# Weighted sums in three visits of four tiles, statistics between row maxima, and the first key projection one item earlier

## What was changed

In place of six visits of two tiles, the weighted sums of an item are made in three visits of four; tiles 8 to 11 are summed in the next item, and there are six buffers of probabilities instead of four. The slots of scores, values and context transposes are handed out in another order to match, and the maxima of the next item are placed anew between the scores. The second group of context transposes comes after the visit of tiles 4 to 7. The projection of the first block of keys, and its two reads (`high_keys` and `low_keys` of block 0), are moved from the start of an item to the end of the one before. The context statistics, in two buffers now, stand singly between the row maxima instead of in groups, and the variances stand behind the first two maxima.

```diff
-NB = 4
+NB = 6
...
-    stats = sb("stats", [JP, NT, 6])
+    stats = [sb(f"stats{u}", [JP, NT, 6]) for u in range(2)]
...
-    TILE_SLOT = [0, 1, 2, 3, 5, 7, 8, 9, 10, 11, 12, 14]
-    VALUES_SLOT = [4, 6]
-    CTX_SLOT = [13, 15]
-    NO_CTX_SLOT = TILE_SLOT[:11] + [13]
+    TILE_SLOT = [0, 1, 2, 3, 5, 6, 7, 8, 10, 11, 13, 14]
+    VALUES_SLOT = [4, 9]
+    CTX_SLOT = [12, 15]
+    NO_CTX_SLOT = TILE_SLOT[:10] + [12, 13]
...
-    EARLY_TILES, LATE_TILES = range(0, 6), range(6, NT)
+    EARLY_TILES, LATE_TILES = range(0, 7), range(7, NT)
...
         if prepare:
-            project_keys(pe, b + 1, 0, 1 - u, False)
             project_keys(pe, b + 1, 1, 1 - u, False)
         score(pe, b, u, 0, kind)
         if prepare:
             project_keys(pe, b + 1, 2, 1 - u, False)
+        maxima(1)
         score(pe, b, u, 1, kind)
-        maxima(2)
         score(pe, b, u, 2, kind)
+        maxima(1)
         if not first:
-            for n in range(10, NT):
+            for n in range(8, NT):
                 weighted_sum(pe, b - 1, 1 - u, n, "no context" if kind == "last" else "full")
-        maxima(2)
         score(pe, b, u, 3, kind)
         maxima(2)
         if prepare:
             project_values(pe, b + 1, 0, (slot(b, VALUES_SLOT[0]), VALUES_SLOT[0] % 2), False)
+        score(pe, b, u, 4, kind)
+        maxima(3)
+        for n in range(0, 4):
+            weighted_sum(pe, b, u, n, kind)
+        score(pe, b, u, 5, kind)
         maxima(2)
-        score(pe, b, u, 4, kind)
-        for n in range(0, 2):
-            weighted_sum(pe, b, u, n, kind)
+        score(pe, b, u, 6, kind)
+        maxima(2)
+        score(pe, b, u, 7, kind)
         maxima(1)
         if prepare:
             project_values(pe, b + 1, 1, (slot(b, VALUES_SLOT[1]), VALUES_SLOT[1] % 2), False)
         maxima(1)
...
         score(pe, b, u, 8, kind)
-        maxima(2)
+        maxima(3)
         score(pe, b, u, 9, kind)
-        for n in range(6, 8):
-            weighted_sum(pe, b, u, n, kind)
+        if ahead:
+            transpose_ctx(pe, b + 2, u, 0, (slot(b, CTX_SLOT[0]), CTX_SLOT[0] % 2), False)
         maxima(2)
         score(pe, b, u, 10, kind)
+        maxima(2)
+        score(pe, b, u, 11, kind)
         maxima(1)
-        for n in range(8, 10):
+        for n in range(4, 8):
             weighted_sum(pe, b, u, n, kind)
...
-        score(pe, b, u, 11, kind)
-        if kind == "full":
+        if ahead:
             transpose_ctx(pe, b + 2, u, 1, (slot(b, CTX_SLOT[1]), CTX_SLOT[1] % 2), False)
         if prepare:
             turn_maxima(pe, b + 1)
+        if ahead:
+            project_keys(pe, b + 2, 0, u, False)
```

ScalarE's step follows the same order: `high_keys` of block 0 goes from its first place to its last, the second `read_values` from behind exponential 4 to behind exponential 7, and the first `read_ctxT` from behind exponential 10 to behind exponential 9. VectorE's step becomes:

```diff
-        if prepare:
-            low_keys(dve, b + 1, 0, False)
-        if ahead:
+        if late:
             row_statistics(dve, b + 2, u, LATE_TILES)
         if prepare:
             low_keys(dve, b + 1, 1, False)
             low_keys(dve, b + 1, 2, False)
-        if ahead:
-            variances(dve, b + 2, False)
-        if prepare:
-            for i in range(NM):
-                if i == 5 and not first:
-                    read_sums(dve, b - 1, 1 - u)
-                maximum(dve, b + 1, i, False)
-        elif not first:
+        statistics_ahead(EARLY_TILES[0:1])
+        maxima(range(0, 2))
+        if late:
+            variances(dve, b + 2, u, False)
+        maxima(range(2, 4))
+        if not first:
             read_sums(dve, b - 1, 1 - u)
+        statistics_ahead(EARLY_TILES[1:2])
+        maxima(range(4, 14))
+        statistics_ahead(EARLY_TILES[2:3])
+        maxima(range(14, 18))
+        statistics_ahead(EARLY_TILES[3:4])
+        maxima(range(18, NM))
         if prepare:
             join_maxima(dve, b + 1, False)
-        if layer == 0 and more:
-            row_statistics(dve, b + 3, 1 - u, EARLY_TILES[0:3])
-        if prepare:
             maxima_rows(dve, b + 1, 1 - u, first)
-        if layer == 0 and more:
-            row_statistics(dve, b + 3, 1 - u, EARLY_TILES[3:6])
+        statistics_ahead(EARLY_TILES[4:7])
+        if ahead:
+            low_keys(dve, b + 2, 0, False)
```

More of the change, by code:

```diff
@@ L912, in row_statistics, with variances @@
         for n in tiles:
-            nc.vector.bn_stats(stats[:, n, :], raw[u][:, n, :]).then_inc(m["stat"], 1)
-    def variances(dve, q, first):
+            nc.vector.bn_stats(stats[u][:, n, :], raw[u][:, n, :]).then_inc(m["stat"], 1)
+    def variances(dve, q, u, first):
         if not first:
@@ L919, in variances @@
         for n in range(NT):
-            nc.vector.bn_aggr(mv[:, n, :], stats[:, n, :]).then_inc(m["aggr"], 1)
+            nc.vector.bn_aggr(mv[:, n, :], stats[u][:, n, :]).then_inc(m["aggr"], 1)
         dve.wait_ge(m["aggr"], NT * (q + 1))
@@ L1095, in weighted_sum @@
         mm.then_inc(m["summed"], 1)
-    EARLY_TILES, LATE_TILES = range(0, 6), range(6, NT)
+    EARLY_TILES, LATE_TILES = range(0, 7), range(7, NT)
     def tensor_step(pe, b, u, first, kind):
-        prepare = kind != "last"
+        prepare, ahead = kind != "last", kind == "full"
         done = iter(range(NM))
@@ L1133, in tensor_step @@
         maxima(1)
-        score(pe, b, u, 5, kind)
-        for n in range(2, 4):
-            weighted_sum(pe, b, u, n, kind)
-        maxima(2)
[L1138 to L1143, removed]
         score(pe, b, u, 8, kind)
-        maxima(2)
+        maxima(3)
         score(pe, b, u, 9, kind)
-        for n in range(6, 8):
-            weighted_sum(pe, b, u, n, kind)
+        if ahead:
+            transpose_ctx(pe, b + 2, u, 0, (slot(b, CTX_SLOT[0]), CTX_SLOT[0] % 2), False)
         maxima(2)
         score(pe, b, u, 10, kind)
+        maxima(2)
+        score(pe, b, u, 11, kind)
         maxima(1)
-        for n in range(8, 10):
+        for n in range(4, 8):
             weighted_sum(pe, b, u, n, kind)
-        if kind == "full":
-            transpose_ctx(pe, b + 2, u, 0, (slot(b, CTX_SLOT[0]), CTX_SLOT[0] % 2), False)
-        maxima(1)
-        score(pe, b, u, 11, kind)
-        if kind == "full":
+        if ahead:
             transpose_ctx(pe, b + 2, u, 1, (slot(b, CTX_SLOT[1]), CTX_SLOT[1] % 2), False)
@@ L1161, in tensor_step @@
             turn_maxima(pe, b + 1)
+        if ahead:
+            project_keys(pe, b + 2, 0, u, False)
         assert not prepare or next(done, None) is None
     def scalar_step(act, b, u, first, kind):
-        prepare = kind != "last"
+        prepare, ahead = kind != "last", kind == "full"
         if prepare:
-            high_keys(act, b + 1, 0, False)
             high_keys(act, b + 1, 1, False)
@@ L1175, in scalar_step, with statistics_ahead, maxima @@
             read_values(act, b + 1, 1 - u, 0, VALUES_SLOT[0] % 2, first)
-        exponential(act, b, u, 4, kind, first)
+        for n in range(4, 8):
+            exponential(act, b, u, n, kind, first)
         if prepare:
             read_values(act, b + 1, 1 - u, 1, VALUES_SLOT[1] % 2, first)
-        for n in range(5, 11):
+        for n in range(8, 10):
             exponential(act, b, u, n, kind, first)
-        if kind == "full":
+        if ahead:
             read_ctxT(act, b + 2, 0, CTX_SLOT[0] % 2)
-        exponential(act, b, u, 11, kind, first)
-        if kind == "full":
+        for n in range(10, NT):
+            exponential(act, b, u, n, kind, first)
+        if ahead:
             read_ctxT(act, b + 2, 1, CTX_SLOT[1] % 2)
+            high_keys(act, b + 2, 0, False)
     def vector_step(dve, b, u, first, kind, more):
-        prepare, ahead = kind != "last", kind == "full" and layer == 0
-        if prepare:
-            low_keys(dve, b + 1, 0, False)
-        if ahead:
+        prepare, ahead = kind != "last", kind == "full"
+        late, early = ahead and layer == 0, more and layer == 0
+        def statistics_ahead(tiles):
+            if early:
+                row_statistics(dve, b + 3, 1 - u, tiles)
+        def maxima(tiles):
+            if prepare:
+                for i in tiles:
+                    maximum(dve, b + 1, i, False)
+        if late:
             row_statistics(dve, b + 2, u, LATE_TILES)
@@ L1195, in vector_step @@
             low_keys(dve, b + 1, 2, False)
-        if ahead:
-            variances(dve, b + 2, False)
-        if prepare:
-            for i in range(NM):
-                if i == 5 and not first:
-                    read_sums(dve, b - 1, 1 - u)
-                maximum(dve, b + 1, i, False)
-        elif not first:
-            read_sums(dve, b - 1, 1 - u)
+        statistics_ahead(EARLY_TILES[0:1])
[4 more added lines that the diff above has]
+        if not first:
+            read_sums(dve, b - 1, 1 - u)
+        statistics_ahead(EARLY_TILES[1:2])
[4 more added lines that the diff above has]
+        maxima(range(18, NM))
         if prepare:
             join_maxima(dve, b + 1, False)
-        if layer == 0 and more:
-            row_statistics(dve, b + 3, 1 - u, EARLY_TILES[0:3])
-        if prepare:
             maxima_rows(dve, b + 1, 1 - u, first)
```

(12 more changed lines are left out.)

## The computation

```python
xs = _layernorm(src, ln2_g, ln2_b)                 # [32, 1500, 128]
k2, v2 = (_heads(t) for t in jnp.split(xs @ ed_wkv, 2, axis=-1))
q2 = _heads(xq @ ed_wq)                            # [32, 16, 56, 8]
wei2 = jnp.einsum('bhtd,bhjd->bhtj', q2, k2) * scale
wei2 = jax.nn.softmax(wei2, axis=-1)
ed_out = _merge(jnp.einsum('bhtj,bhjd->bhtd', wei2, v2)) @ ed_wproj + ed_bproj
```

## Where the time went without the edit

| what | before |
|---|---|
| median of 3 runs | 1985.56 us (1984.71 to 1985.84) |
| the profiled execution, its time | 1985.82 us |
| the profiled execution, its span | 1984.1 us, granted clock 0.965 |
| PE busy | 1765.1 us (89%) |
| PEld (weight loads) busy | 1389.2 us (70%) |
| DVE busy | 1361.9 us (69%) |
| ACT busy | 1155.5 us (58%) |
| POOL busy | 639.7 us (32%) |
| row maxima, L938 on DVE | 1344 of 671 ns |
| exponentials, L971 on ACT | 768 of 917 ns |
| context statistics, L913 on DVE | 384 of 279 ns |

### Its profile

The page is one execution under the profiler, slowest core; times in us unless marked ns, Lnnn a source line. Parts: engine busy times, 40 slices in busy tenths (PEclk is TensorE's granted clock), DMA queues, the critical chain, the costliest instruction groups (busy, mean ns, idle before and its releaser), DMA issues. The chain is left out here.

```text
span 1984.1 us, 57062 instructions
## 1 busy us (share of the span) xinstructions
PE 1765.1 (89%) x20836; PEld 1389.2 (70%) x20836; DVE 1361.9 (69%) x3027; ACT 1155.5 (58%) x1501; POOL 639.7 (32%) x577
## 2 busy tenths in 40 slices
PE   5677569999999999999999569999999999999995
PEld 4444347777777777777777448777778777788874
DVE  3478477777777777777775346667666666767755
ACT  2255436666656666666666546666666666666653
POOL 1388454444444444444440111111111111111103
PEclk9899779999999999999999879999999999999997
DMA  2000045555555555555543055666555555556540
GB/s 54 1 0 0 29 114 124 121 119 121 127 124 123 123 125 126 127 127 124 123 107 64 13 134 128 136 132 130 129 128 128 127 127 128 130 130 133 124 91 19
DMA packets 92241, 206.97 MB, mean 104 GB/s; under 512 B 53532, under 2 KB 59452, under 8 KB 92156
## 3 DMA queue, kind: packets, MB, share of 16 engines
q1 hardware_dynamic: 90188, 204.85, 46.0%
q10 hardware_dynamic: 1968, 0.96, 0.2%
HBM read 51.83 MB, written 0.92 MB: 27 GB/s over the span
## 5 line engine op out<-in xcount | busy, mean ns | idle before, releaser
L938 DVE TENSOR_REDUCE c_part_max<-ps 128x1 f32<-128x500 f32 x1344 | 839.1, 671 | 330.9 <-PE ps L1051 330.8
L971 ACT ACTIVATE c_probs<-ps 125x896 f32<-125x896 f32 x768 | 697.0, 917 | 336.2 <-PE ps L1075 245.6
L1051 PE MATMUL ps<-c_k_hi,c_q_blk 128*128 128x500 f32 x1344 | 533.0, 444 | 27.5 <-DVE c_k_lo L929 22.5
L1075 PEld LDWEIGHTS ps<-c_q_op,c_k_op 103*125 103x125 f32 x3072 | 454.6, 190 | 116.5 <-issue 65.1
L1075 PE MATMUL ps<-c_q_op,c_k_op 103*125 103x224 f32 x3072 | 498.6, 285 | 12.7 <-DMA c_k_op<-c_k_hi 9.0
L875 POOL TENSOR_TENSOR c_q_op<-c_q_parts,quad_mask 96x224 fp32r<-96x224 f32 x256 | 136.0, 560 | 962.8 <-DMA c_q_parts<-oT_all 655.5
L1091 PE MATMUL ps<-c_probs,c_v_op 125*32 125x168 f32 (+1 forms) x12288 | 376.7, 263 | 1.0 <-ACT c_probs L971 1.0
L1091 PEld LDWEIGHTS ps<-c_probs,c_v_op 125*32 125x32 f32 x12288 | 298.8, 110 | 73.7 <-issue 15.6
L1051 PEld LDWEIGHTS ps<-c_k_hi,c_q_blk 128*128 128x128 f32 x1344 | 229.4, 189 | 105.9 <-DVE c_part_max L938 47.1
L1063 PEld LDWEIGHTS ps<-wv,c_ctxT 128*125 128x125 f32 x1536 | 187.6, 187 | 5.2
L1032 PE MATMUL ps<-c_ctxT,wk 128*128 128x500 f32 x384 | 189.9, 605 | 0.5 <-ACT c_ctxT L978 0.5
(11 more groups left out here) (139 smaller groups left out, 1455.5 us busy)
## 6 DMA issues: line engine op xcount, KB each, us to landing
c_k_op<-c_k_hi SPq DMA_DIRECT2D x512, 187.5 KB, 5.1
c_raw<-in_ctx_dram SPq DMA_DIRECT2D x64, 750.0 KB
c_k_op<-c_k_lo SPq DMA_DIRECT2D x256, 187.5 KB, 5.1
c_q_parts<-q_hi SPq DMA_DIRECT2D x512, 7.0 KB, 3.7
c_q_parts<-oT_all SPq DMA_DIRECT2D x256, 7.0 KB, 2.3
x_all<-in_x_dram SPq DMA_DIRECT2D x1, 896.0 KB
out_dram<-p_yb SPq DMA_DIRECT2D x8, 112.0 KB, 1.8
w<-in_L_xattn_ff_w_dram ACTq DMA_DIRECT2D x1, 256.0 KB
```

The lines of the kernel that those rows point to most:

```text
L938: nc.vector.tensor_reduce(part_max[:, i // 3, i % 3:i % 3 + 1], ps[:, 4 + i % 3, 0:JB], AX.X, ALU.max).then_inc(m["max_done"], 1)
L971: nc.scalar.activation(probs[n % NB][:, :].rearrange("p (a n) -> p a n", a=2), ps[0:JP, 2 * k:2 * k + 2, 0:2 * GT], ACT.Exp).then_inc(m["s ...
L1051: nc.tensor.matmul(ps[:, 4 + a, 0:JB], rows, k_hi[:, JB * a:JB * a + JB], start=True, stop=True).then_inc(m["max_scored"], 1)
L1075: mm = nc.tensor.matmul(ps[0:JP, 2 * k + g // 2, GT * (g % 2):GT * (g % 2) + GT], k_op[u][:, g, JP * n:JP * n + JP], q_op[u][:, g, :, :].r ...
```

## Timing with the edit

Change in run time: -4.4%.

The kernel went from 1985.13 us (median of 4 runs, 1983.53 to 1985.84) to 1897.91 us (4 runs, 1891.58 to 1902.31): a ratio of 0.9559, 95% interval 0.9531 to 0.9588, or 87 us less. The forecast was 1906 us.

The account below looks back on a forecast made before the run. TensorE was taken to bound both cross attentions. Savings of 0.83 us for 31 second-layer items (26 us) and 1.73 us for 31 first-layer items (54 us) made 80 us, so 1906 us, range 1880 to 1942.

Parts of the forecast that it names:

- TensorE bounds both layers: Both cross attentions: TensorE is the limit, at 24.28 us an item in the second layer and 25.68 us in the first.
- A visit saved is worth 0.13 us, three are 0.4 us an item: Weighted sums on TensorE: three visits instead of six, each visit saved giving back 0.13 us, 0.4 us an item.
- The wait of 0.43 us in front of the second context transposes goes: TensorE's 0.43 us wait for ScalarE's first read goes, as a four-tile visit now stands between the two transposes.
- 0.9 of the 1.40 us on VectorE's side: First layer: key 0 ready before the item and variances after two maxima give back 0.9 of 1.40 us an item.
- A wait of 0.3 to 0.5 us for low keys stays in the first layer: First layer: VectorE still has early and late statistics ahead of low keys 1, so some 0.3 to 0.5 us stays.
- The statistics cost 0.28 us of VectorE's time each: VectorE, first layer: three last early and five late statistics, about 0.28 us each, still precede low keys 1.
- The way to slower, ScalarE's bunched reads at the item's end: ScalarE work bunched at item's end delays TensorE 1.3 us in 64 items: +30 us, 2015 us; slower given 0.08.

## Afterwards

### Why the prediction was right, and where its parts were not

The kernel became 87 us faster where 80 us were forecast (1898 us for 1906 us), and the reason given, that TensorE bounds both layers and gets shorter work, is right. That the sum came out so near is luck: the savings were larger than forecast, and a new wait, which was not seen, took 37 us back. With this wait removed (the first of the statistics made three items ahead put behind nine row maxima on VectorE) the kernel took 1861 us, which is below the stated range of 1880 to 1942 us. The main cause of the gain is the smaller number of visits of weighted sums, each worth 0.32 us of TensorE: three are 0.95 us of the 1.55 us that an item of the second layer won, and with six visits again and the rest of the change kept the kernel took 1928 us.

- **TensorE bounds both layers.** Right but for the stalled items of the first layer. In the second layer the changed kernel's TensorE shows no wait in the steady items.
- **A visit saved is worth 0.13 us, three are 0.4 us an item.** The direction was right, the size was not. With the three visits split in six again, a row maximum between the halves, an item of the second layer took 23.59 us instead of 22.64: 0.95 us, 0.32 us a visit. The estimate matches the inner part alone (1.67 us for four tiles, 2 x 0.90 us for two pairs) and left out what the products on both sides of a visit lose, some 0.1 us on each side. Nor did the row that it was read from behave as forecast: the idle time of the weight loads of the sums was 73.7 us over 384 visits and is 72.8 us over 192. The Trainium skill states, in "TensorEngine Tiling (Array Packing)", section "Key Properties", that a change of the tiling mode drains TensorE. The weighted sums use weights 32 columns wide between products with 125 or 128, and the 0.32 us agrees with such a price, though no run here separates it from other costs of a change. In the first layer the same split cost 0.59 us an item only, since it hid a wait for low keys there.
- **The wait of 0.43 us in front of the second context transposes goes.** Right as to the wait. After the change the transposes follow the visit directly; no run undid this alone. By the starts it was 0.49 us: score 11 to transposes took 1.02 us, where a score in front of a product of another kind takes 0.53 us. With the visits this gives 1.44 of the 1.55 us that an item of the second layer won (24.19 to 22.64 us).
- **In the first layer, the first key made one item earlier and the variances behind two maxima bring back 0.9 of the 1.40 us on VectorE's side.** The size was right, both causes were wrong. The distance between the items of the two layers went from 1.47 us (25.66 and 24.19) to 0.43 us (23.07 without the new wait, and 22.64), so 1.04 us came back. But with the first key back in its own item, and the rest of the change kept, undisturbed items still took 23.13 us against 23.12; and with the variances put back in front of the maxima the kernel took 1864 us against 1861, its items 23.07 us as before. What the runs show in their place is where the second row maximum stands on TensorE: put back behind the second score, together with the first maximum, items took 23.50 instead of 23.07 us and the kernel 14 us more. The other 0.6 us was not tested. The rows before the change show 0.50 us of it in the four maxima and the score that stood between a visit of two tiles and the value projection: they took 2.09 us from start to start (701.28 to 703.37), where the second layer took 1.59 us (1520.63 to 1522.22), as TensorE's maxima waited for VectorE's. A visit of four tiles now stands there and gives VectorE the time; that is a reading, not shown by a run.
- **A wait of 0.3 to 0.5 us for low keys stays in the first layer.** Right in the steady items: 0.32 us of waiting is left in front of the second maximum, behind the statistics and low keys that the prediction named, and their items take 0.43 us more than those of the second layer.
- **The statistics cost 0.28 us of VectorE's time each.** This is where the sum failed: it counted what they take and had nothing for what they wait for. The first of the statistics for three items ahead was put right behind the low keys, ahead of the row maxima, and it needs a context load that SyncE issues only behind 16.3 us of key and query copies. VectorE's idle time in front of the statistics rose from 15.7 to 67.8 us, and nearly every second item waited. With these statistics put behind nine row maxima the kernel took 1861.3 us instead of 1897.9, and all items of the loop 23.07 us.
- **The way to slower, ScalarE's bunched reads at the item's end.** It did not come: no wait of TensorE on ScalarE is left in the steady items of either layer. ScalarE does wait at the end of an item for the sums before exponentials 10 and 11, as forecast (1.77 us before 603.73), but TensorE doesn't wait for it.

### What to carry to other kernels

Where TensorE is full, weighted sums with narrow weights are better made in few long visits: here every extra change to them and back cost 0.32 us in the second layer, and 0.2 us in the first, where a wait hid part of it. When work is moved ahead on an engine that runs in order, ask not only how long it takes but when its input lands, and how long the queue that brings it is busy with other issues; the wait is paid by everything behind it. A wait that feeds on the length of the item shows as slow and fast items in turn, which averages and busy shares hide (TensorE was busy for 89% of the span before and after); the distance of one instruction that runs once an item shows it at once.

### What the runs showed of the hardware

The wait for the context load also cost clock. In the changed kernel, after a wait of 1.76 us in the first layer (preceded by full work, 18.00 of 18 us from 560 to 578), the granted clock fell. The first fence is PE's timeline; the second is the answer on stretches, whose columns are the stretch, its length, PE busy, the granted clock, the share and rate of DMA:

```profile
587.74 0.49 PE L1051 MATMUL ps<-c_k_hi,c_q_blk 128*128 128x500 f32 x1 [1.76 <-DVE c_part_max L938]
588.07 3.20 PE L1063 MATMUL ps<-wv,c_ctxT 128*125 128x128 f32 x16
```

```profile
585.00:588.00 3.00, 1.24 (x17) 1.00 1.01 236
588.00:591.00 3.00, 3.00 (x18) 0.58 1.05 208
```

The same 16 instructions of the value projection take 1.91 us at full clock and 3.20 us here, with a granted clock of 0.58 in the stretch, that is mostly at the lower of the two levels, 1.2 GHz. So the item with a wait of 1.76 us took 26.71 us, 3.6 us over the undisturbed 23.1. The same followed a wait of 1.87 us in item 27, which took 26.81 us, while a wait of 1.93 us, in the item of 25.22 us, left the clock alone; so the length of the wait does not decide it by itself. The first two slow items took 8.9 and 7.4 us over 23.1, of which the waits are 7.42 and 4.46 us; I estimate from these that the lower clock behind the waits cost the remaining 1.5 and 2.9 us. The mean clock between 300 and 400 us was 0.93. It was 1.00 in the kernel before, and in the kernel with these statistics behind nine row maxima. The Trainium skill says in "TensorE: Matmul & The Clock Gate", section "HAM oscillation — how this bites in real kernels", that waits in which TensorE is idle can throw it back to the lower clock. The trace agrees, with the 3.20 us beside it, though the waits of that page's example are longer than these 1.76 and 1.87 us.
